# Layer 0's normalisation in one loop, and layer 1's router and query/key projection in one block

**Profile.** How to read it: one execution, slowest core, us unless ns; L and a number is a source line. 1 busy time by engine, 2 the same in 40 slices (tenths; PEclk the granted TensorE clock), 3 DMA queues, 4 the chain that set the end, 5 groups by cost and what they waited for, 6 DMA issues and landing times. The chain is left out here.

```text
span 1960.6 us, 36442 instructions
## 1 busy us (share of the span) xinstructions
PE 1672.6 (85%) x11472; PEld 1029.0 (52%) x11473; DVE 1168.4 (60%) x1727; ACT 851.1 (43%) x1613; POOL 316.3 (16%) x512
## 2 busy tenths in 40 slices
PE   4697999999996996738799389999999999999946
PEld 3464666666665885613799234444444444444415
DVE  4673222222223775663556279989989899899713
ACT  2321222222223331303444037777777777777730
POOL 1201121211213440010640101111111111111100
PEclk9998999999998997869899669999999999999978
DMA  5440111111112121138353334444444434444126
GB/s 157 154 147 24 43 45 45 45 45 43 48 38 84 56 62 57 60 117 305 121 170 106 77 57 74 81 83 83 78 76 74 73 73 82 84 81 79 21 70 209
DMA packets 108936, 168.04 MB, mean 86 GB/s; under 512 B 22852, under 2 KB 69956, under 8 KB 108460
## 3 DMA queue, kind: packets, MB, share of 16 engines
q1 hardware_dynamic: 98284, 137.87, 27.2%
q0 software_dynamic: 10560, 28.85, 6.4%
HBM read 119.59 MB, written 46.55 MB: 85 GB/s over the span
## 5 line engine op out<-in xcount | busy, mean ns | idle before, releaser
L1698 ACT ACTIVATE prob<-ps_attn 128x512 f32<-128x512 f32 x1024 | 555.9, 595 | 251.4 <-PE ps_attn L1642 182.4
L1724 DVE TENSOR_REDUCE top<-ps_attn 128x2 f32<-128x1024 f32 x512 | 601.1, 1219 | 89.1 <-PE ps_attn L1618 59.8
L1635 PE MATMUL ps_attn<-q_stack,k_stack 54*128 54x512 f32 (+3 forms) x1408 | 260.1, 410 | 43.6 <-ACT prob L1698 12.3
L1635 PEld LDWEIGHTS ps_attn<-q_stack,k_stack 54*128 54x128 f32 x1408 | 118.2, 185 | 312.3 <-ACT prob L1698 268.5
L1655 PE MATMUL ps_attn<-prob,v_stage 128*32 128x512 f32 x2048 | 274.5, 608 | 0.2 <-ACT prob L1698 0.2
L1611 PE MATMUL ps_attn<-k_stack,q_stack 52*128 52x512 f32 (+3 forms) x1408 | 215.8, 383 | 43.4 <-DMA tri_by_key<-in_tri_by_key 32.0
L1293 DVE TENSOR_TENSOR hidden<-silu,ps_routed 128x512 f32<-128x512 f32 x72 | 49.5, 688 | 214.1 <-PE ps_routed L1221 214.1
L1611 PEld LDWEIGHTS ps_attn<-k_stack,q_stack 52*128 52x128 f32 x1408 | 129.4, 193 | 65.7 <-DMA tri_by_key<-in_tri_by_key 32.5
L1221 PE MATMUL ps_routed<-wg,rows_t 128*128 x288 | 137.5, 600 | 1.2 <-ACT rows_t L1260 0.7
L1230 PE MATMUL ps_routed<-wd,hidden_t 128*128 x576 | 136.2, 379 | 1.0 <-DVE hidden_t L1298 1.0
L1221 PE MATMUL ps_routed<-wu,rows_t 128*128 x288 | 135.6, 593 | 0.0
(11 more groups left out here) (282 smaller groups left out, 2494.3 us busy)
## 6 DMA issues: line engine op xcount, KB each, us to landing
k_stack<-k_dram SPq DMA_DIRECT2D x192, 128.0 KB
y_rows_dram<-y_rows SPq DMA_DIRECT2D x72, 128.0 KB, 1.7
xn_rows_dram<-xn_stage SPq DMA_DIRECT2D x64, 128.0 KB, 1.7
wi_raw<-in_wi SPq DMA_DIRECT2D x8, 1024.0 KB, 5.6
wo_raw<-in_wo SPq DMA_DIRECT2D x8, 1024.0 KB
q_dram<-qk_part SPq DMA_DIRECT2D x16, 512.0 KB, 3.6
k_dram<-qk_part SPq DMA_DIRECT2D x16, 512.0 KB, 4.4
q_stack<-q_dram SPq DMA_DIRECT2D x64, 128.0 KB
```

The costliest lines, as they stand in the source:

```text
L1635: last = T.matmul(ps[:, banks[h], a - half * 512:b - half * 512], ks[s][tile, side, kb * P:(kb + 1) * P].bitcast(F22), qs[s][tile, a:b].bi ...
L1698: nc.scalar.activation(prob[kb % 2][:, c, :], ps[:, SCORE_BANKS[u % 3], :], ACT.Exp, scale=UNIT[c % 2]).then_inc(exp_ready, 1)
L1724: V.reduce_max(top[:, half, :, qb], ps[:, 2 * half:2 * half + 2, :], AX.X).then_inc(s1_read, 1)
```

**Old kernel.**

| | before |
|---|---|
| time, median of 3 | 1967.91 us |
| the profiled execution: time / span | 1962.41 us / 1960.6 us |
| TensorE busy | 1672.6 us, 85% |
| VectorE busy | 1168.4 us, 60% |
| ScalarE busy | 851.1 us, 43% |
| GpSimd busy | 316.3 us, 16% |
| HBM read / written | 119.59 MB / 46.55 MB |
| mean granted TensorE clock | 0.946 |

**Reference program.**

```python
xn = _layernorm(x)
x = x + _L0_attn_ref(xn, ..., b_out) + _L0_ffn_ref(xn, ...)   # selective scan; shared expert + top 2 of 8 experts
xn = _layernorm(x)
x = x + _L1_attn_ref(xn, ...) + _L1_ffn_ref(xn, ...)          # ALiBi attention, 16 heads; top 2 of 8, capacity 160
return x
```

**Modification.** Layer 0: the four chunks become one unrolled loop. The statistics of the next chunk are made two tiles at a time inside the loop, its variance at tile 4 and its inverse root at tile 5 of the chunk. SyncE counts up the staging buffers first, and ScalarE issues the loads of the remaining tables and of the scan's weights. The bias `b_out` is added to `X` by GpSimd in `routed_experts`, one tile after every two gathers for the first 64 of 72 blocks.

Layer 1: `norm_and_route` and `project_qk` become `norm_route_and_qk`. TensorE goes straight from the loop to the projection, through six banks (eight before), with the rank matmuls after projection 7 and the placing matmuls from projection 16 on. VectorE's low parts are set between the steps of the router chain. The gather of the first expert rows, which ran beside the projection, waits for the token table at the end of the block.

```diff
 # norm_route_and_scan, SyncE
+            for s in range(XN):
+                sp.sem_inc(xn_stored[s], 16)
             load_x(0)
             for dst, src in tables["first"]:
                 sp.dma_start(dst, src).then_inc(first_tables, 16)
             sp.dma_start(wr[:], wr_src).then_inc(wr_loaded, 16)
             for c in range(1, CHUNKS):
                 load_x(c)
-            for dst, src in tables["rest"]:
-                sp.dma_start(dst, src).then_inc(rest_tables, 16)
-            sp.wait_ge(cleared, 2)
...
-            sp.dma_start(bo[:], w["b_out"].to_broadcast([P, D])).then_inc(scan_loaded, 16)
-            for s in range(XN):
-                sp.sem_inc(xn_stored[s], 16)
 # GpSimd
-            pool.wait_ge(scan_loaded, 7 * 16)
-            for c in range(CHUNKS):
-                pool.wait_ge(xn_ready, (c + 1) * CT)
-                with pool.Fori(0, CT) as i:
-                    nc.gpsimd.tensor_tensor(X[:, i + c * CT, :], X[:, i + c * CT, :], bo[:], ALU.add).then_inc(x_biased, 1)
 # TensorE
-            for c in range(CHUNKS):
-                pipelined(pe, CT, transpose, logits, unroll=XN, first=c * CT)
+            transpose(0)
+            for i in range(NT):
+                if i + 1 < NT:
+                    transpose(i + 1)
+                logits(i)
 # ScalarE
+            for dst, src in tables["rest"]:
+                act.dma_start(dst, src).then_inc(rest_tables, 16)
...
-            for c in range(CHUNKS):
-                cols = slice(c * CT, (c + 1) * CT)
-                act.wait_ge(var_ready, c + 1)
-                nc.scalar.activation(root[:, cols], var[:, cols], ACT.Sqrt).then_inc(root_ready, 1)
-                by_twos(act, CT, copy, first=c * CT)
+            root_of(0)
+            act.wait_ge(cleared, 2)
+            for b in range(BATCH):
+                act.dma_start(b3[32 * b:32 * b + N_STATE, :], w["bcd_alog"]).then_inc(small_loaded, 16)
+            for f in range(3):
+                c0 = 2 * D + f * N_STATE
+                act.dma_start(w3[:, :, f, 0:N_STATE], w["in"][:, :, c0:c0 + N_STATE]).then_inc(scan_loaded, 16)
+            act.dma_start(wz[:], w["in"][:, :, D:2 * D]).then_inc(scan_loaded, 16)
+            act.dma_start(wo[:], w["out"]).then_inc(scan_loaded, 16)
+            act.dma_start(bz[:], w["b_z"]).then_inc(scan_loaded, 16)
+            for i in range(NT):
+                copy(i)
+                if i % CT == VAR_AT and i // CT + 1 < CHUNKS:
+                    root_of(i // CT + 1)
 # VectorE
-            statistics(0)
-            for c in range(CHUNKS):
-                mean_and_rstd(c)
-                if c + 1 < CHUNKS:
-                    statistics(c + 1)
-                pipelined(dve, CT, normalise, keep_logits, ahead=2, unroll=XN, first=c * CT)
+            statistics(0, 0, CT)
+            variance(0)
+            inverse_root(0)
+            normalise(0)
+            normalise(1)
+            for i in range(NT):
+                c, at = i // CT + 1, i % CT
+                if i + 2 < NT:
+                    normalise(i + 2)
+                keep_logits(i)
+                if c < CHUNKS:
+                    if at < VAR_AT:
+                        statistics(c, 2 * at, 2 * at + 2)
+                    elif at == VAR_AT:
+                        variance(c)
+                    elif at == VAR_AT + 1:
+                        inverse_root(c)
 # routed_experts, GpSimd
-            by_twos(pool, BLOCKS0, gather)
+            pool.wait_ge(bias_loaded, 16)
+            with pool.Fori(0, NT) as j:
+                for s in range(2):
+                    gather(j * 2 + s, s, j)
+                nc.gpsimd.tensor_tensor(X[:, bass.ds(j, 1), :].rearrange("p o d -> p (o d)"), X[:, bass.ds(j, 1), :].rearrange("p o d -> p (o d)"),
+                                        bo[:], ALU.add)
+            by_twos(pool, BLOCKS0 - 2 * NT, gather, first=2 * NT)
 # norm_route_and_qk (new), GpSimd
+            pool.wait_ge(token_ready, 1)
+            for s in range(XN):
+                pool.wait_ge(xn_stored[s], stored(NT // XN - 1))
+            start["gather"](pool, 0)
 # TensorE, after pipelined(pe, NT, transpose, logits, unroll=XN); RANK_AFTER = 7, PLACE_FROM = 16, BANKS = 6
+            def project(n):
+                g, r = n // RT, n % RT
+                pe.wait_ge(low_ready, n + 1)
+                for k in range(HC):
+                    last = nc.tensor.matmul(ps[:, n % BANKS, :], wqk[:, k, r * P:(r + 1) * P], xnT[:, k, g * N:(g + 1) * N],
+                                            start=(k == 0), stop=(k == HC - 1))
+                last.then_inc(qk_done, 1)
...
+            for n in range(GROUPS * RT):
+                project(n)
+                if n == RANK_AFTER:
+                    pe.wait_ge(oh_ready, 1)
+                    nc.tensor.matmul(ps_rank, const["tri"], OHb[:], start=True, stop=True)
+                    nc.tensor.matmul(ps_total, const["ones"], OHb[:], start=True, stop=True).then_inc(rank_done, 1)
+                if n == PLACE_FROM - 1:
+                    pe.wait_ge(totals_read, 1)
+                    nc.tensor.matmul(ps_table, const["ones"], zeros[:], start=True, stop=False)
+                if n >= PLACE_FROM and (n - PLACE_FROM) % 2 == 0 and (n - PLACE_FROM) // 2 < NC // W:
+                    place((n - PLACE_FROM) // 2)
 # VectorE, ahead of the loop (wqk, q_unit_row, bqk, q_unit) and after it; LOW_FIRST, LOW_SECOND, LOW_THIRD, LOW_FOURTH = 4, 7, 10, 13
+            dve.wait_ge(loaded, 16 * 4)
...
+            for n in range(LOW_FOURTH, GROUPS * RT):
+                low(n)
+                if (n - LOW_FOURTH) % 2 == 1 and (n - LOW_FOURTH) // 2 < NC // W:
+                    one_hots((n - LOW_FOURTH) // 2)
```

More of the change, by code:

```diff
@@ L412, in _, with root_of, copy @@
             act.sem_inc(xt_kept, 2)
-            def copy(i, s, turn):
+            for dst, src in tables["rest"]:
+                act.dma_start(dst, src).then_inc(rest_tables, 16)
+            def root_of(c):
+                cols = slice(c * CT, (c + 1) * CT)
+                act.wait_ge(var_ready, c + 1)
+                nc.scalar.activation(root[:, cols], var[:, cols], ACT.Sqrt).then_inc(root_ready, 1)
+            def copy(i):
+                s = i % 2
                 act.wait_ge(xt_done, made(i))
@@ L450, in _, with statistics, variance @@
             V.memset(zeros[:], 0.0).then_inc(zeros_ready, 1)
[L452 to L461, removed]
+            def statistics(c, first, last):
+                if first == 0:
+                    dve.wait_ge(x_loaded[c], 16)
+                for t in range(c * CT + first, c * CT + last):
+                    done = V.bn_stats(st[:, t, :], X[:, t, :])
+                if last == CT:
+                    done.then_inc(stats_made, 1)
+            def variance(c):
+                dve.wait_ge(stats_made, c + 1)
                 cols = slice(c * CT, (c + 1) * CT)
-                mean_c, sd_c, var_c, root_c, quot_c = mean[:, cols], sd[:, cols], var[:, cols], root[:, cols], quot[:, cols]
+                mean_c, sd_c, var_c = mean[:, cols], sd[:, cols], var[:, cols]
                 V.tensor_tensor(sd_c, st[:, cols, 1], st[:, cols, 4], ALU.subtract)
@@ L1307, in _, with norm_route_and_qk @@
             turned(BLOCKS0 - 1, 1, 0)
-def project_qk(nc, signals, X, xnT, w, q_dram, k_dram, bias_dram, start):
+RANK_AFTER = 7
+PLACE_FROM = 16
+LOW_FIRST, LOW_SECOND, LOW_THIRD, LOW_FOURTH = 4, 7, 10, 13
+def norm_route_and_qk(nc, signals, X, st, xnT, xn_dram, wr_src, const, route, v_out, w, q_dram, k_dram, bias_dram, start):
+    L, G, TG = 1, G1, NT // G1
+    NC = 2 * NT
+    NCE = E * NC
+    NB = BLOCKS1
     N = 512
@@ L1314, in project_qk @@
     GROUPS = TOK // N
+    BANKS = 6
+    PER_STORE = 16 * 4
     with phase(nc, signals) as stack:
         m = stack.memory
+        sd = m.sb("mean_diff1", [P, NT])
+        mean = m.sb("mean1", [P, NT])
+        var = m.sb("var1", [P, NT])
+        root = m.sb("root1", [P, NT])
+        quot = m.sb("quot1", [P, NT])
+        rstd = m.sb("rstd1", [P, NT])
+        XN = 4
+        xn = [m.sb(f"xn_stage1_{s}", [P, D]) for s in range(XN)]
+        xt = [m.sb(f"xt_stage1_{s}", [P, HC, P]) for s in range(2)]
+        wr = m.sb("w_router1", [P, HC, E])
+        LG = m.sb("logits1", [P, NT, E])
+        PR = m.sb("scores1", [P, NT, E])
+        A1 = m.sb("work_a1", [P, NT, E])
+        A2 = m.sb("work_b1", [P, NT, E])
+        pick = m.sb("pick1", [P, NT])
+        OH = m.sb("onehot1", [P, G, E, 2, TG])
+        OHb = m.sb("onehot_bf1", [P, NCE], BF16)
+        T = m.sb("totals1", [P, NCE])
+        S = m.sb("totals_up_to1", [P, NCE])
+        R = m.sb("rank1", [P, NCE])
+        dest = m.sb("dest1", [P, NC])
+        keep = m.sb("keep1", [P, NC])
+        row_i = m.sb("row_i1", [P, NC], I32)
+        lo_i = m.sb("row_in_block_i1", [P, NC], I32)
+        hi_i = m.sb("row_block_i1", [P, NC], I32)
+        lo = m.sb("row_in_block1", [P, NC])
+        hi = m.sb("row_block1", [P, NC])
+        W = 8
```

(205 more changed lines are left out.)

414 lines of the change are left out of this document (75 added, 339 removed).

**Predicted.** Layer 0 was taken as paced by the VectorE, TensorE and ScalarE handshake, layer 1 by VectorE's router chain, then TensorE's projection. 1967.9 - 19 - 35 = 1914 us, 8 in 10 between 1902 and 1929.

**Effect.** Faster: a run takes 3.0% less time than it did.

The changed kernel takes 1907.59 us (median of 4 runs, 1904.14 to 1908.38) against 1967.15 us before (4 runs, 1961.76 to 1972.24): ratio 0.9697, 95% interval 0.9674 to 0.9719, 59.6 us less. The profiled execution spans 1902.3 us, 58.3 us less than before.

A forecast was written before the change was run, and what follows sets the result against it.

The forecast's parts named there:

- The forecast for the merged stretch: Layer 1's router chain merged with query/key projection: 58 us of work on either engine plus 7 of stalls, 65 us; gain 35.
- 7 us of stalls: Layer 1's merged stretch: allowance because VectorE and TensorE hand over in fixed order through six banks.
- the two engines alternating to 135 us: Layer 1, slower side: fixed order prevents overlap, 135 us in place of 105, kernel near 1979 us; slower given 0.02.
- a later start of layer 1's loop and the gather, no longer hidden, cost 5 us: Layer 1: loop waits for the projection's weights and the gather follows the token table, together costing 5 us.
- counting up the staging buffers first gives 7.7 us, of which ScalarE's DMA issues take back 3.5: Layer 0's start: first tile released without 7.7 us delay; ten loads on ScalarE take back 3.5; gain 4 us.
- 15 of the 25 us in the joins go: Layer 0's loop: joins between chunks take 25 us; spread through the loop, 9 to 10 remain; gain 15 us.
- the bias adds go off the path: Routed experts: bias adds move to GpSimd beside the gathers, off the path; no separate size given.
- 2 less than forecast: Layer 0's forecast total: gain 15 + 4 = 19 us, from the joins and the earlier start.
- 6 more: Layer 1's forecast total: gain 35 us, from 105 us to a 65 us merged stretch plus 5 us of costs.

**Why the prediction was right, and what it missed.**

The forecast was 1914 us, 54 us less than before; measured were 1907.6 and 59.6 less.

**Main cause: VectorE's router chain of layer 1 now runs beside TensorE's query/key projection.** Before, the chain held VectorE for 38.5 us while TensorE had under 5 us of work; 7.8 us passed between the blocks; then the projection held TensorE for 58.5 us: 104.8 us from the end of layer 1's loop to the last low part (what VectorE takes out of each projection, after ScalarE has taken its part). After, it is 64.2 us, in which TensorE is busy for 60.0 and VectorE for 55.4. With the same merged block but the chain first and the projection after it, the stretch was 96.6 us and the kernel took 1942.3 us in place of 1907.6. So the overlap is worth 32.4 us and the dropped block change 8.2. With the merged block alone, layer 0 untouched, the kernel took 1926.8 us (ratio 0.9787), two thirds of the gain.

**The forecast for the merged stretch, 58 us of work on either engine and 7 us of stalls, 65 us: right in sum, and in part by luck, for two errors cancel.** It measured 64.2. The 58 us of TensorE were read from a stretch that begins after the projection's first 4.4 us of matmuls; all of them took 57.0 us before, without the chain's own, and in the merged stretch TensorE was busy for 60.0. The stalls were smaller than allowed: one wait of 2.4 us for the rows of the first placing matmul, and at the end 1.5 us in which the last projection passes through ScalarE and VectorE. For a free bank TensorE waited 0.2 us in all: while VectorE was in its chain, TensorE filled banks, and VectorE then took three or four low parts in a row (0.68 us each) without a wait. The merged block was run with six banks alone, so how many it takes isn't shown. The way by which it could have become slower, the two engines alternating to 135 us, did not occur.

**The forecast that a later start of layer 1's loop and the gather, no longer hidden, cost 5 us: this term was mis-sized, and it is the largest part of the 6 us by which the forecast was too high.** The projection's weights came with the other loads: VectorE's idle time ahead of its means went from 6.19 to 6.58 us, and the scaling of the weights added some 0.7 us ahead of the first tile. Means and loop together took 55.5 us in place of 56.5, but that 1 us is the clock's: in the five profiled kernels with the merged block they took 55.5 to 60.2 us, and at a clock nearly like that of before 57.1. The gather, issued from 867 to 874 us, lies beside the landing of the last key store, for which SyncE waits 5.2 us after its last issue, to 874.3; from the last low part to the next block's first transpose it took 10.7 us in place of 9.9. So the 5 us were 1 to 2.

**The forecast that counting up the staging buffers first gives 7.7 us, of which ScalarE's DMA issues take back 3.5: right in size.** The first tile came 6.6 us earlier, as the first scale was itself ready 1.05 us later, and the first copy 4.3 us earlier, as ScalarE had ten loads to issue first, 0.5 us each. The later scale goes with the loads' new place: VectorE's statistics began at 8.2 to 8.9 us in the four profiled kernels where ScalarE issues these loads, and at 7.0 to 7.5 in the three where SyncE does. With the loads back on SyncE the loop ended 3.8 us later; 4 had been forecast.

**The forecast that 15 of the 25 us in the joins go, the work between layer 0's chunks of eight tiles: right in size, with a cause left out.** From first copy to the end of the loop it went from 61.5 to 45.4 us, 16.1 less. Not all of this is the new order of work: GpSimd's bias adds had stretched VectorE's steps in the joins (up to 0.76 us in place of 0.16). From the chain's first step to its first reciprocal the three joins took 3.06, 3.56 and 3.55 us before, and the first chunk, beside no adds, 1.23: by an estimate from these, 6.5 us in sum. Put back into the new loop the adds cost 3.4 us. The two shares weren't separated by a run with the old chunks and no adds.

**The forecast that the bias adds go off the path: not quite.** The adds did, and the routed stage kept its length (412 us from first to last transpose in both). But GpSimd waits for the bias before its first gather, and that load is issued only when the block begins: 2.9 us more between token table and first transpose, 7.95 in place of 5.07. With the bias back in layer 0's loop this was 5.06 again.

In sum, by the traces: layer 0 gives 20.4 - 2.5 - 0.9 = 17 us, 2 less than forecast, and layer 1 40.6 + 1.0 - 0.8 = 41 us, 6 more; with layer 0's part alone the kernel took 1950.1 us (ratio 0.9915), with layer 1's alone 1926.8 (0.9787), and the product of these ratios, 0.9704, is the whole's 0.9697 within its interval.

**What to carry to other kernels.**

Where one engine runs a chain of small steps while another idles, and the next stage has the roles the other way round, add up each engine's busy time over both stages: the merged stretch came to the larger sum (60 us) and 4 us more. Buffers between the two (here six banks) let each stay in its own work for several steps; that they are what makes the sum reachable is argued from the low parts in a row and the 0.2 us of waits for a bank, not shown by a run with fewer. The one wait that stood in the fixed order, 2.4 us before the first placing matmul, asks for that matmul to be set one or two projections later; this was not run. And whatever is moved to a new place brings its load with it: the bias cost 2.9 us because its load begins only with the block that needs it. To issue it one stage earlier is the remedy to try, and was not run either.

**What the runs showed of the hardware.**

**After an idle time TensorE's clock was at its low level, and for how long differed between kernels with the same code there.** Layer 1's loop begins after some 12 us without matmuls. Timeline of the kernel with layer 1's part alone, the keeping of each tile's values:

```profile
773.97 0.42 DVE L1214 TENSOR_TENSOR v<-ps_route,b_v 128x256 f32 x1 [3.58 <-PE ps_route L1112]
776.85 0.42 DVE L1214 TENSOR_TENSOR v<-ps_route,b_v 128x256 f32 x1 [2.06 <-PE ps_route L1112]
779.71 0.43 DVE L1214 TENSOR_TENSOR v<-ps_route,b_v 128x256 f32 x1 [2.02 <-PE ps_route L1112]
782.59 0.43 DVE L1214 TENSOR_TENSOR v<-ps_route,b_v 128x256 f32 x1 [2.06 <-PE ps_route L1112]
784.38 0.42 DVE L1214 TENSOR_TENSOR v<-ps_route,b_v 128x256 f32 x1 [0.49 <-PE ps_route L1112]
```

And of the changed kernel, where the same code ran:

```profile
754.85 0.42 DVE L1236 TENSOR_TENSOR v<-ps_route,b_v 128x256 f32 x1 [3.29 <-PE ps_route L1134]
756.34 0.42 DVE L1236 TENSOR_TENSOR v<-ps_route,b_v 128x256 f32 x1 [0.66 <-PE ps_route L1134]
```

Tiles follow each other at 2.87 us at the low level of the clock (granted 0.50, 1.2 GHz) and at 1.48 us at the high one (1.0, 2.4 GHz). The first kernel kept the low level for three such intervals, the second for none: means and loop took 59.7 us in the first and 55.5 in the second, though the two differ in layer 0 alone. So the traces are compared stage by stage, not by their spans. The Trainium skill, page "TensorE: Matmul & The Clock Gate", section "What's actually happening", says that the clock has these two levels, that activity brings up the higher one, and that the moment varies from run to run; the trace agrees.

It also fell in the middle of a stage. TensorE's wait of 2.4 us inside the merged stretch stands in four profiled kernels. In three of them (the changed kernel, layer 1's part alone, the bias back in the loop) the granted clock was then at 0.50 for 2 us or more, the next eight projection matmuls took 5.3 to 5.4 us in place of 3.68, and the stretch was 64.0 to 64.2 us; in the fourth (layer 0's loads back on SyncE) the clock stayed at 1.00 behind a wait of 2.41 us, the eight took 3.68, and the stretch was 62.5. So a short wait of TensorE cost its own 2.4 us and, in three of four executions, 1.7 us more.

**GpSimd's additions stretch some of VectorE's operations and leave others alone.** Beside the adds (eight in 6.04 us), a tensor_tensor and a tensor_scalar on 8 elements in SBUF took 0.72 and 0.73 us in place of 0.17, and the normalising of a tile, a tensor_scalar too, 0.76 in place of 0.41. The reciprocals on 8 elements, also in SBUF, stayed at 0.20, and keeping the logits, with one input in PSUM, at 0.15 to 0.17. The Trainium skill, page "SBUF — State Buffer", section "SBUF: two separate sides", has VectorE and GpSimd share one pair of ports under an exclusive lock that is held for a whole instruction, and lets only those operations of VectorE ask for it that have two inputs in SBUF, against a GpSimd operation that reads SBUF, or run in a mode that uses both ports. A wait of up to one add, for the tensor_tensor and not for the reciprocal, agrees with that; which mode the tensor_scalar ran in, no row shows.

**A DMA issue costs the engine that makes it.** ScalarE's issues of small loads took about 0.5 us each and stood in its stream: the first copy came 4.82 us after ScalarE's last compute instruction.
